# Tiles turned in halves, and three groups of early loads asked for at other points

## The diff under test

A tile is turned in two halves of four matmuls, each into any single bank; before, all eight matmuls went into two adjacent banks. The front weights behind kv and q are asked for once tile 3 is normalised (before: tile 6). The projection weights of layer 0 are asked for once the key norms of block 1 are done (before: once tile 13 is normalised). In the plan, the loads of x have an earlier rank, the first residual loads of layer 0 stand behind the key norms of block 3, the turning has a later rank and the rope and decompression steps an earlier one, and the estimate for a short matmul is higher.

```diff
+PACE = 3
 def mm_cost(cols, n=1):
-    return n * max(cols, 110) / 512 * 0.2155 + 0.015
+    return n * max(cols, 230) / 512 * 0.2155 + 0.015
...
-        add("sp", "ldx", t, cost=0.4, rank=r - 30, mb=0.5)
+        add("sp", "ldx", t, cost=0.4, rank=r - 60, mb=0.5)
...
-            add("pe", "tp", t, cost=mm_cost(128, 8), rank=r - 20, gets=(("tp", t), 2, [0, 2, 4, 6]))
-            add("act", "te", t, 0, cost=0.6, rank=r - 20, frees=[("tp", t)])
-            add("dve", "te", t, 1, cost=0.7, rank=r - 20, frees=[("tp", t)])
+            for hf in range(2):
+                add("pe", "tp", t, hf, cost=0.36, rank=r - 5, gets=(("tp", t, hf), 1, EVERY))
+                add("dve" if hf else "act", "te", t, hf, cost=0.7 if hf else 0.6, rank=r - 20, frees=[("tp", t, hf)])
...
     for b in range(4):
-        r = 28.0 + b * 32.0
+        r = 22.0 + b * 32.0
         for key in ("k", "q"):
...
-            add("sp", "ldy", l, t, cost=0.4, rank=rr - 10, mb=0.5)
+            add("sp", "ldy", l, t, cost=0.4, rank=rr - 10, mb=0.5, behind=[("nmx", 3, "k")] if l == 0 else ())
...
-            t, = key
+            t, hf = key
             L.wait_ge("xb", t)
             L.wait_ge("ceye")
-            L.take(("tp", t))
-            for c in range(8):
-                i_ = e.matmul(bank(("tp", t), 128, c * 128), xb[:, (t % 2) * 1024 + c * 128:(t % 2) * 1024 + c * 128 + 128],
-                              eye[:, :], start=True, stop=True)
-            i_.then_inc(*L.sig("tp", t))
+            L.take(("tp", t, hf))
+            for c in range(4):
+                o = (t % 2) * 1024 + hf * 512 + c * 128
+                i_ = e.matmul(bank(("tp", t, hf), 128, c * 128), xb[:, o:o + 128], eye[:, :], start=True, stop=True)
+            i_.then_inc(*L.sig("tp", t, hf))
...
             if k not in ("kv", "q"):
-                L.wait_ge("xb", 6)
+                L.wait_ge("xb", PACE)
...
             else:
-                L.wait_ge("xb", 13)
+                L.wait_ge("nmx", 1, "k")
                 L.wait_ge("stb2")
```

More of the change, by code:

```diff
@@ L1068, in vector_step @@
                 if t - 2 < BY_PE:
-                    L.wait_ge("tp", t - 2)
+                    L.wait_ge("tp", t - 2, 0)
+                    L.wait_ge("tp", t - 2, 1)
                 else:
@@ L1091, in vector_step @@
             t, hf = key
-            L.wait_ge("tp", t)
+            L.wait_ge("tp", t, hf)
             if t == 0:
@@ L1095, in vector_step @@
             e.tensor_copy(out=vap(HT[0], 4 * hf * HC + 16 + t * 128, [(HC, 4), (1, 128)]),
-                   in_=vap(P, L.bank(("tp", t)) * 512 + hf * 512, [(128, 4), (1, 128)])).then_inc(*L.sig("te", t, hf))
+                   in_=vap(P, L.bank(("tp", t, hf)) * 512, [(128, 4), (1, 128)])).then_inc(*L.sig("te", t, hf))
         elif kind == "qce":
```

## The computation

```python
xn = _layernorm(x)
# s: latent attention
kv_c = xn @ W_kv; kv_c = kv_c * rsqrt(mean(kv_c**2) + EPS) * g_kv
q_c = xn @ W_q
k = concat(kv_c @ W_kdec, rope(xn @ W_krope))      # 16 heads, 64 + 32
q = concat(q_c @ W_qdec, rope(q_c @ W_qrope))
v = kv_c @ W_vdec
s = softmax_causal(q @ k.T / sqrt(96)) @ v @ W_o
# g: two layers
y = xn
for l in range(2):
    q, k, v = split(shift_token(y) @ wqkv[l])      # 8 heads of 64
    q, k = rotary_xpos(l2norm(q) * qs, l2norm(k) * ks)
    y = y + local_attention(q, k, v) @ wo[l]       # windows of 512
    a, g = split(layernorm(shift_token(y)) @ w1[l] + b1[l])
    y = y + (a * gelu(g)) @ w2[l] + b2[l]
out = x + s * silu(y)
```

## Where the time went without the edit

| | before |
|---|---|
| time, median of 3 runs | 1975.85 us (1972.88 to 2005.52) |
| profiled execution, time | 1976.62 us |
| profiled execution, span of the slowest core (6) | 1975.1 us |
| spans of the 8 cores | 1952.2 to 1975.1 us |
| TensorE matmul busy | 1845.1 us (93%) |
| ScalarE busy | 977.1 us (49%) |
| VectorE busy | 811.5 us (41%) |
| GpSimd busy | 465.2 us (24%) |
| mean granted TensorE clock, core 6 | 0.983 |
| chain that ended last | TensorE 79%, VectorE 5%, DMA 5% |

### Profiler output for the unedited kernel

The page is one execution under the profiler, slowest core; times in us unless marked ns, Lnnn a source line. Parts: engine busy times, 40 slices in busy tenths (PEclk is TensorE's granted clock), DMA queues, the critical chain, the costliest instruction groups (busy, mean ns, idle before and its releaser), DMA issues.

```text
span 1975.1 us, 27685 instructions; the slowest of 8 cores (1952.2 to 1975.1 us)
## 1 busy us (share of the span) xinstructions
PE 1845.1 (93%) x8543; PEld 796.5 (40%) x8714; DVE 811.5 (41%) x1437; ACT 977.1 (49%) x1415; POOL 465.2 (24%) x575
## 2 busy tenths in 40 slices
PE   3889999997999899999999999998999899999999
PEld 2334333332444344444444433333444344444443
DVE  5745467885522222222222278776422222122223
ACT  2546557776211787611378656665222887112211
POOL 1436563331322000011000153432222000110133
PEclk9989999997999999999999999997999999999999
DMA  6974431439998344445254232339998231663563
GB/s 150 209 152 128 147 89 56 110 86 175 183 202 139 73 110 121 119 77 79 41 129 116 71 104 81 108 105 182 184 184 126 65 106 42 146 120 75 152 211 128
DMA packets 166945, 241.20 MB, mean 122 GB/s; under 512 B 79962, under 2 KB 96874, under 8 KB 166676
## 3 DMA queue, kind: packets, MB, share of 16 engines
q1 hardware_dynamic: 127636, 166.01, 29.5%
q0 software_dynamic: 39168, 73.42, 24.7%
HBM read 239.35 MB, written 60.83 MB: 152 GB/s over the span
## 4 chain that ended last, share of the span: by engine, by line
PE 79%; DVE 5%; DMA 5%; ACT 4%; issue 4%; SPq 1%; POOL 1%; DVEq 0%; ACTq 0%; POOLq 0%
PE P L989 27%; PE P L1004 15%; PE P L1019 6%; PE P L1033 5%; PE P L894 5%; PE P L947 3%; PE P L1043 3%; PE P L964 3%; PE P L935 2%; PE P L976 2%; PE P L830 2%; PE P L852 1%; DMA hA<-nb 1%; DMA hB<-nb 1%; ACT mT L1542 1%
## 5 line engine op out<-in xcount | busy, mean ns | idle before, releaser
L1530 ACT ACTIVATE gl<-P,cols 128x512 bf16<-128x512 f32 (+1 forms) x176 | 120.9, 687 | 477.8 <-PE P L989 461.1
L1542 ACT ACTIVATE mT<-P,negc 128x1024 bf16<-128x1024 f32 (+1 forms) x320 | 301.6, 983 | 74.9 <-PE P L1019 72.6
L989 PE MATMUL P<-hA,w 128*128 128x512 bf16 x1348 | 299.8, 382 | 9.8 <-DVE yt L1234 5.1
L989 PE MATMUL P<-hB,w 128*128 128x512 bf16 x1347 | 297.3, 380 | 5.1 <-ACT gl L1530 1.9
L1004 PE MATMUL P<-w,mida 128*128 128x512 bf16 x1000 | 244.8, 379 | 2.4 <-DVE midb L1289 1.1
L1694 POOL DMA_DIRECT2D w<-w x176 | 94.0, 540 | 558.7 <-PE P L989 499.2
L1289 DVE SCALAR_TENSOR_TENSOR mida<-P,cols,gl 128x512 bf16<-128x512 f32 x128 | 96.0, 750 | 312.0 <-ACT gl L1530 312.0
L989 PEld LDWEIGHTS P<-hA,w 128*128 128x128 bf16 x1376 | 134.9, 98 | 173.8 <-issue 14.8
L989 PEld LDWEIGHTS P<-hB,w 128*128 128x128 bf16 x1376 | 134.3, 98 | 167.5 <-issue 6.9
L1480 ACT ACTIVATE pT<-P,lgt 128x1024 bf16<-128x1024 f32 (+1 forms) x224 | 171.6, 792 | 55.9 <-PE P L947 36.5
L1019 PE MATMUL P<-qh,kh 96*128 96x512 bf16 (+3 forms) x640 | 162.3, 347 | 11.8 <-ACT mT L1542 10.9
(11 more groups left out here) (167 smaller groups left out, 2235.1 us busy)
## 6 DMA issues: line engine op xcount, KB each, us to landing
w<-w POOLq DMA_DIRECT2D x220, 256.0 KB, 6.9
yw<-y_h SPq DMA_DIRECT2D x24, 512.0 KB, 3.8
y_h<-yw SPq DMA_DIRECT2D x24, 512.0 KB, 2.7
y_h<-yt SPq DMA_DIRECT2D x18, 512.0 KB, 3.1
xs<-x SPq DMA_DIRECT2D x16, 512.0 KB, 7.3
y_h<-ytx SPq DMA_DIRECT2D x14, 512.0 KB, 4.5
vh<-v_h SPq DMA_DIRECT2D x9, 768.0 KB, 7.4
v_h<-vs SPq DMA_DIRECT2D x16, 384.0 KB, 4.0
```

The lines of the kernel that those rows point to most:

```text
L989: i_ = e.matmul(bank((kind, l, hh, m, sp)), FF[l]["w1"][:, n * 2048 + c * 256 + o:n * 2048 + c * 256 + o + 128], hcol(HT[1 - l], c, hh * 1 ...
L1530: e.activation(out=FF[l]["gl"][0:rows[1] - rows[0], n * 512:n * 512 + 512], in_=bank(tile, rows=rows), func=AF.Gelu, bias=lcol(l, "b1g", m ...
L1542: e.activation(out=FF[l]["mT"][:, n * 1024 + lo:n * 1024 + hi], in_=bank(("ms", h, qb, j), hi - lo, lo), func=AF.Exp, bias=negc[:, h:h + 1 ...
```

## On the chip

Change in run time: +0.9%.

| | before | changed |
|---|---|---|
| time, median of 7 runs | 1975.32 us | 1996.63 us |
| ratio | | 1.009 (95% interval 1.0062 to 1.0119) |
| profiled execution, time | 1976.62 us | 1996.63 us |
| spans of the 8 cores | 1952.2 to 1975.1 us | 1977.4 to 1995.1 us |
| TensorE matmul busy, core 4 | 1857.9 us | 1861.7 us |

The change makes the kernel slower by 0.9%. In some executions, whatever the kernel, a pair of cores or a whole die is granted a lower clock, so the medians are of all executions, the ratios leave out those that it lengthens most, and the lengths of stages and the mean cores leave out every disturbed pair. The mean core is the mean span of the cores that are left, over all executions of a kernel, with its 95% interval; it is less noisy than the slowest core.

A forecast was written before the change was run, and what follows sets the result against it. The prediction took TensorE, busy for 93% of the span, as the bound and counted only its losses in the first 250 us: -4, -2, -3, -3 and +3 us, in sum -9 us, or 1967 us, range 1952 to 1983 us.

The forecast's parts named there:

- The first 34.5 us stay as they are: Start of the kernel: first x tiles land late, nothing in the change takes traffic from in front of them; no gain.
- The front's rope weights asked for at tile 3, -4 us: From 62 to 80 us: asked for some 10 us earlier, the rope weights are there in time; -4 us.
- Turning the tiles in halves, -2 us: From 92.5 to 122 us: turning tiles 12 to 15 in halves returns about half of 4.46 us idle; -2 us.
- fewer gaps for the clock, -3 us: From 80 to 122 us: with fewer gaps ahead, half of up to 5.9 us lost to low clock returns; -3 us.
- The later projection weights of layer 0, +3 us: At 165 to 190 us: the moved 6 MB meet the third block's stores, where TensorE has hardly a gap; +3 us.
- -3 us for the freed store queue: From 134 to 166.5 us: TensorE's 3.9 us idle falls away with projection weights and residual tiles later; -3 us.
- the other side: Slower case: moved weights hold the store queue, TensorE waits 12 us or more, reordered front loses its gain; about 1985 us.

## Review

### Why the prediction was wrong

**The main cause was not in the sum.** The forecast was 1967 us (1952 to 1983), 9 us faster; measured were 1996.63 us. The prediction counted only the first 250 us and put the raised estimate at nothing, without a reason. The change also raised the floor in the estimate of short matmuls from 110 to 230 columns, and the program's order is made from these estimates, so the attention and feed-forward stages of both layers were reordered: of the 23.6 us that lie between the two profiled executions in the mean of six cores, 17.6 arise behind the front. With this one number put back the kernel took 1981.12 us, ratio 1.0038 (0.9997 to 1.0079), instead of 1.0090, and the mean core, over all executions, lost 6.9 us instead of 23.0. And in the kernel before, with nothing changed but this estimate for the local attention's matmuls, the ratio was 1.006 (1.0038 to 1.0083); for the latent attention's alone 1.0048 (1.0025 to 1.007). TensorE waits there for results of VectorE that the old order had covered with other matmuls, in the mean of eight cores 9.7 us for the local mask instead of 5.7 us, 4.9 us for the normalised heads instead of 1.0 us and 6.6 us for the latent mask instead of 0.9 us; for the local exponentials it waits 3.6 us less. With the estimate put back the first three are 3.7, 1.2 and 0.9 us. How the rest of the loss behind the front divides is not shown.

**The first 34.5 us stay as they are: wrong.** TensorE is busy there for 7.78 us instead of 4.04. The loads of x got an earlier rank, three of them go out ahead of the constants, and the first product with the kv weights starts at 30.6 us instead of 34.5 us. The prediction had passed over the rank as if it did nothing.

**The front's rope weights asked for at tile 3, -4 us: right in the mechanism, large in the size.** They left 15 us earlier, and the wait for them is 0.3 us in core 4 instead of 4.2 us; in the mean of eight cores it was 2.3 us and is gone.

**Turning the tiles in halves, -2 us, and fewer gaps for the clock, -3 us: the right direction, not separated.** From 92.5 to 122 us TensorE idles for 0.38 us in core 4, instead of 4.46 us in the slowest core before, at a granted clock of 1.00 instead of 0.84. The stretch from 80 to 92.5 us still has 0.80. No run split these two parts.

**The later projection weights of layer 0, +3 us, against -3 us for the freed store queue: mis-sized.** The prediction had them meet the third block's stores at 165 to 190 us, at a cost of 3 us. They leave at 142 us, into the second block's query stores, which go out through six buffers; a store takes 22.59 us to land and TensorE stands for 18.6 us. The granted clock then falls to 0.80 over 150 to 200 us, that is, part of the stretch is at 1.2 GHz instead of 2.4 GHz. What the front had gained by 150 us, 15.3 us of TensorE's busy time, is gone by 250 us, and the front ends 6.0 us later. With the weights asked for at tile 13 again the front ended 9.4 us earlier, the longest wait was 6.0 us, and the mean core took 12.4 us less; but the kernel was still at 1.0072 (1.0008 to 1.0135), and the estimate put back gave 16.1 us, so this is the second cause, and not far behind the first. With both put back the mean core was 2.0 us faster than before. The prediction had named this as the way to the other side, at 12 us or more and 1985 us; it gave it too little weight, for the trace before already had SyncE's queue held for 18.50 us, and a query store landing after 24.5 us, behind the same load. There it cost little because TensorE then had projections to do whose results stay on the chip.

**The clock.** Little of the loss comes as clock: counting half of TensorE's busy time at the lower level as lost, worked out from the recorded clock stretches, it is 30.4 us instead of 25.2 in the mean of the six cores. The low level follows the waits and mostly falls within them: in core 4 it lasts from 156.6 us for 20.5 us, after TensorE had come to rest at 153.6 us, and TensorE starts again at 172.2 us.

**Is the raised estimate nearer to the chip?** In the latent attention, no: from the start of a 128-column matmul to the next start the trace has 55 ns, as against 69 ns estimated with the old floor and 112 with the new. The Trainium skill, "TensorE: Matmul & The Clock Gate", section "Wait — 56ns, not 53.3ns?", gives 55.6 ns for it at the full clock, and the trace agrees. In the local attention it is 67 ns for the values, where the old floor is the nearer one, and 148 ns for the scores, where the new one is (medians, core 4, before). Yet there too the order that it produced was slower.

**What stays open.** The parts do not add up: on the mean core the raised estimate costs 12.3 us in the local attention alone and 7.7 us in the latent attention alone, both at once in the kernel before 6.5 us, with a front that was 6.8 us shorter, and in the changed kernel 12.6 to 16.1 us. With estimate and weights both put back, the ratio is 0.9982 (0.9927 to 1.0037): for the slowest core it is not shown that the rest of the change is worth anything. Which of its pieces (the halves, the front weights, the ranks, the residual tiles) gives the 2.0 us of the mean core was not tried.

### What to carry to other kernels

Where a program's order comes from estimates, a constant in the estimate is a change to the whole kernel: list the steps whose estimate it moves and compare the orders, before summing up what a diff does in the place where it seems to act. Before moving a bulk load, look for the stretch where its neighbours' buffers are shortest, not where its own queue is idle: a held store queue is free while results stay on chip, and can cost nearly its whole length (18.6 of 22.6 us here) once they go out through a ring of six buffers. A step that waits for a DMA, put ahead of a mask in an engine's order, hands the DMA's wait to TensorE.

### What the runs showed of the hardware

A DMA transpose of one 128x1024 tile from 1300 to 1400 us, at the end of layer 1's attention and beside the feed-forward weights' loads, took a median of 4.8 to 12.0 us to land, by core, in the kernel before, and 3.9 to 11.3 us in the changed one. Core 4 of the changed kernel is the extreme: 18.4 us for its four from 1340 to 1400 us. And 128 KB stores that usually land in some 3 us took up to 20 to 26 us in every core of both kernels when they were issued just behind a 6 MB load of another queue: the two have queues of their own, and yet the load holds up the stores.
